# The first unit's index rows: one narrow load of five rows, spread over the partitions by TensorE, in place of five broadcast loads

**Profiler page.** The page is one execution under the profiler, slowest core; times in us unless marked ns, Lnnn a source line. Parts: engine busy times, 40 slices in busy tenths (PEclk is TensorE's granted clock), DMA queues, the critical chain, the costliest instruction groups (busy, mean ns, idle before and its releaser), DMA issues.

```text
span 406.2 us, 8453 instructions
## 1 busy us (share of the span) xinstructions
PE 376.8 (93%) x3274; PEld 368.5 (91%) x3274; DVE 209.1 (51%) x461; ACT 187.7 (46%) x417; POOL 291.2 (72%) x280
## 2 busy tenths in 40 slices
PE   0488899979999999999999999999999999999897
PEld 0487899979999999999999999999999999999786
DVE  0798848453438444582438444482428544471222
ACT  2355354436544454435553454435553454526530
POOL 4788778777777777777777777787777777777200
PEclk9998999999999999999999999999999999999999
DMA  8999356463536354443535453354525443432540
GB/s 193 242 241 241 94 126 149 101 138 80 113 81 136 100 105 107 100 122 85 119 79 132 100 101 110 92 125 91 127 71 116 122 94 99 93 88 64 142 106 20
DMA packets 81361, 47.15 MB, mean 116 GB/s; under 512 B 62833, under 2 KB 69865, under 8 KB 81321
## 3 DMA queue, kind: packets, MB, share of 16 engines
q1 hardware_dynamic: 64184, 16.78, 20.1%
q0 software_dynamic: 8704, 17.84, 18.3%
q10 hardware_dynamic: 8432, 11.98, 11.2%
HBM read 39.65 MB, written 6.93 MB: 115 GB/s over the span
## 4 chain that ended last, share of the span: by engine, by line
PE 80%; DMA 8%; issue 4%; POOL 4%; DVE 1%; ACT 1%; SPq 0%; ACTq 0%; POOLq 0%
PE psO L432 35%; PE psG L446 23%; PE psM L452 13%; PE psT L417 6%; DMA big<-in_tbl 5%; POOL E L401 4%; DMA big<-in_W_top 2%; DMA E<-in_tbl,ids_sb 1%; PE psG L508 1%; PE psO L503 1%; PE psT L503 1%; PE psM L521 1%; ACT high L643 1%; SPq L311 0%; DVE onehot L557 0%
## 5 line engine op out<-in xcount | busy, mean ns | idle before, releaser
L401 POOL DMA_INDIRECT E<-in_tbl,ids_sb x272 | 290.4, 1068 | 87.5 <-issue 80.2
L557 DVE TENSOR_SCALAR onehot<-index,numberf 125x512 fp32r<-125x512 int32 x352 | 164.3, 504 | 76.4 <-PE psO L432 74.3
L432 PE MATMUL psO<-onehot,high 125*128 125x256 f32 x704 | 184.4, 297 | 19.4 <-DVE onehot L557 18.9
L432 PE MATMUL psO<-onehot,low 125*128 125x256 f32 x704 | 176.8, 286 | 0.0
L432 PEld LDWEIGHTS psO<-onehot,high 125*128 125x128 f32 x704 | 136.7, 194 | 21.1 <-DVE onehot L557 20.1
L432 PEld LDWEIGHTS psO<-onehot,low 125*128 125x128 f32 x704 | 137.2, 195 | 0.0
L446 PE MATMUL psG<-big 128*108 128x108 f32 x1024 | 105.7, 263 | 5.3 <-issue 3.6
L446 PEld LDWEIGHTS psG<-big 128*108 128x108 f32 x1024 | 102.3, 174 | 8.7 <-issue 5.5
L684 ACT COPY big<-psG 108x432 f32<-108x432 f32 x128 | 66.3, 519 | 37.6 <-PE psG L446 36.9
L656 ACT COPY big<-psT 128x384 f32<-128x384 f32 (+1 forms) x80 | 41.9, 526 | 53.2 <-PE psT L417 52.7
L671 ACT COPY big<-psO 128x256 f32<-128x256 f32 x80 | 25.9, 376 | 52.7 <-PE psO L432 52.7
(11 more groups left out here) (34 smaller groups left out, 75.7 us busy)
## 6 DMA issues: line engine op xcount, KB each, us to landing
index<-in_ids_o ACTq DMA_DIRECT2D x40, 256.0 KB, 3.7
spread_rows<-big SPq DMA_DIRECT2D x62, 84.5 KB
E<-in_tbl,ids_sb POOLq DMA_INDIRECT x272, 2.7
big<-in_tbl SPq DMA_DIRECT2D x6, 448.0 KB
big<-in_tbl SPq DMA_DIRECT2D x4, 560.0 KB
Z<-spread_rows SPq DMA_DIRECT2D x16, 128.0 KB
spread_rows<-big SPq DMA_DIRECT2D x62, 21.1 KB
Z<-spread_rows SPq DMA_DIRECT2D x16, 47.5 KB
```

The costliest lines, as they stand in the source:

```text
L401: pool.indirect_dma_start(E[:, n % ER, :], None, tables[GATHERED[f]], bass.IndirectOffsetOnAxis(ap=ids_sb[:, t, f:f + 1], axis=0),).then_i ...
L432: last = pe.matmul(psO[kk % 2][:, a * UB:(a + 1) * UB], part[:, chunk, :], onehot[n % OR][:, a, :], start=(c == 0 and a == 0 and part is h ...
L557: dve.tensor_scalar(onehot[n % OR][:], index[kk % IR][0:VR, :, :], numbers[:, c:c + 1], None, ALU.is_equal).then_inc(onehot_ready, 1)
```

**Old kernel.**

| | before |
|---|---|
| time, median of 3 runs (range) | 407.58 us (406.87 to 408.13) |
| the profiled execution's own time / its span | 407.97 us / 406.2 us |
| TensorE matmul busy | 376.8 us (93%) |
| GpSimd busy (272 indirect DMAs of 1068 ns in the mean, in all 290.4 us) | 291.2 us (72%) |
| VectorE / ScalarE busy | 209.1 us (51%) / 187.7 us (46%) |
| moved by DMA, 15 to 32 us / 32 to 60 us | 242 GB/s / 150 GB/s |
| TensorE busy, 15 to 32 us / 60 to 110 us / 200 to 300 us | 15.21 of 17 / 47.46 of 50 / 98.98 of 100 us |
| loads of index rows | 40, 256.0 KB each |

**Reference program.**

```python
e = jnp.stack([tbl_0[ids[:, 0]], ..., tbl_26[ids[:, 26]]], axis=1)   # (2048, 27, 128)
interactions = jnp.einsum('bnd,bmd->bnm', e, e)
z = interactions[:, i, j]                                            # i, j = triu_indices(27, k=1)
h = jnp.concatenate([z, dense_ctx], axis=1)                          # (2048, 367)
h = jnp.maximum(h @ W_top1 + b_top1, 0.0)                            # 512
h = jnp.maximum(h @ W_top2 + b_top2, 0.0)                            # 256
y = h @ W_top3
```

**Patch.** The five index rows of the first unit are loaded by one DMA into five partitions (2 KB each) of a part of `big` that is not in use yet. VectorE turns them into floats and makes, from the identity, five selectors of 5 x 128; TensorE multiplies each selector with the five rows, which puts one row into all 128 partitions of a PSUM bank (five products of 512 columns, the fifth into the bank of the first once that is read), and ScalarE copies each bank into the index buffer that the broadcast load filled before. The one-hot comparison of the first unit reads these floats. From the second unit on the index rows are loaded as before.

```diff
@@ -191,6 +191,13 @@
         assert raw0 >= 2 * QUADS * GW
         raw = [big[0:VR, raw0 + n * WIDE:raw0 + (n + 1) * WIDE] for n in range(RING)]
+        first_ids = big[0:NP, 0:2 * UB].bitcast(I32)
+        first_idf = big[0:NP, 2 * UB:4 * UB]
+        spreader = big[0:NP, 4 * UB:4 * UB + NP * P].rearrange("p (k v) -> p k v", v=P)
+        assert 4 * UB + NP * P <= QUADS * GW
         W1_sb = [sb(f"W1_sb{n}", [P, K1, H1], F32R) for n in range(2)]
         W2_sb = [sb(f"W2_sb{n}", [P, C1, H2], F32R) for n in range(2)]
         W3_sb = [sb(f"W3_sb{n}", [P, C2], F32R) for n in range(2)]
@@ -225,6 +232,10 @@
         ident_ready = sem("ident_ready")
         numbers_made = sem("numbers_made")
         numbers_ready = sem("numbers_ready")
+        first_landed = sem("first_landed")
+        first_made = sem("first_made")
+        first_products = sem("first_products")
+        first_spread = sem("first_spread")
         high_ready = sem("high_ready")
         low_ready = sem("low_ready")
         w_high = sem("w_high")
@@ -262,6 +273,14 @@
         def weight_rows(c):
             return min(P, W1.shape[0] - c * P)
+        first_banks = psM + psG + psM[0:1]
+        assert NP == len(first_banks)
+        def index_loads(kk):
+            return sum(1 for n in range(NP, kk + 1) if n % IR == kk % IR)
         def o_number(i, k, c):
             return UCH * i + ch_before[k] + c
@@ -437,6 +456,8 @@
             def G(t, s):
                 if s == 0:
                     pe.wait_ge(t_copied, NT * (t + 1))
+                    if t == 0:
+                        pe.wait_ge(first_spread, NP)
                     pe.wait_ge(o_copied, UT * NP * (t // UT + 1) - (UT - 1 - t % UT))
@@ -520,6 +541,16 @@
                 for _ in range(n):
                     pe.transpose(psM[1][:, 0:P], ident[:], ident[:])
+            def spread_first(k):
+                if k == NP - 1:
+                    pe.wait_ge(first_spread, 1)
+                pe.matmul(first_banks[k][:], spreader[:, k, :], first_idf, start=True, stop=True)\
+                  .then_inc(first_products, 1)
+            pe.wait_ge(first_made, 2)
+            for k in range(NP):
+                spread_first(k)
             for step in PLAN:
                 if step[0] == "T":
                     T(*step[1:])
@@ -550,11 +581,14 @@
                     return
                 i, k, c = ONEHOTS[n]
                 kk = NP * i + k
-                if c == 0:
-                    dve.wait_ge(index_landed[kk % IR], DMA * (kk // IR + 1))
+                if c == 0 and i == 0:
+                    dve.wait_ge(first_spread, k + 1)
+                elif c == 0:
+                    dve.wait_ge(index_landed[kk % IR], DMA * index_loads(kk))
                 wait_since(dve, o_done, n - OR + 1)
                 numbers = numberf[kinds.index(pair_chunks[k])]
-                dve.tensor_scalar(onehot[n % OR][:], index[kk % IR][0:VR, :, :], numbers[:, c:c + 1], None,
+                rows = index[kk % IR][0:VR, :, :]
+                dve.tensor_scalar(onehot[n % OR][:], rows if i else rows.bitcast(F32), numbers[:, c:c + 1], None,
                                   ALU.is_equal).then_inc(onehot_ready, 1)
             def split_weights_low(n):
@@ -598,6 +632,10 @@
                     dve.tensor_copy(y_sb[:, (UNITS - 1) % 2, u * P:(u + 1) * P], f_banks[m][0:1, 0:P])\
                        .then_inc(y_ready, 1)
+            dve.wait_ge(ident_ready, 1)
+            dve.tensor_copy(spreader, ident[0:NP, 0:NP].unsqueeze(2).to_broadcast([NP, NP, P])).then_inc(first_made, 1)
+            dve.wait_ge(first_landed, DMA)
+            dve.tensor_copy(first_idf, first_ids).then_inc(first_made, 1)
             dve.wait_ge(numbers_made, len(kinds))
             for n in range(len(kinds)):
                 dve.tensor_copy(numberf[n][:], number[n][:]).then_inc(numbers_ready, 1)
@@ -632,7 +670,11 @@
         def _(act):
             def load_index(kk):
-                if kk < NP * UNITS:
+                if kk < NP:
+                    act.wait_ge(first_products, kk + 1)
+                    act.copy(index[kk % IR][:].rearrange("v a b -> v (a b)").bitcast(F32), first_banks[kk][:])\
+                       .then_inc(first_spread, 1)
+                elif kk < NP * UNITS:
                     act.dma_start(index[kk % IR][:].rearrange("v a b -> v (a b)"),
                                   ids_o[kk:kk + 1, :].to_broadcast([P, 2 * UB])).then_inc(index_landed[kk % IR], DMA)
@@ -714,6 +756,7 @@
                                 (W2_whole[:, C1 // 2:, :], W2[H1 // 2:, :].rearrange("(c p) n -> p c n", p=P))):
                     act.dma_start(to, src).then_inc(whole_landed, DMA)
+            act.dma_start(first_ids, ids_o[0:NP, :]).then_inc(first_landed, DMA)
             for kk in range(IR):
                 load_index(kk)
             split_high(0)
```

**Forecast.** Transfers were taken to pace the start, then GpSimd's gapless gathers to limit TensorE at 85.69 us. GpSimd's three terms of about 0.6 us sum to 1.8 us: 407.6 less 1.8 is 405.8 us, between 404.3 and 407.5.

**Effect.** The edit hardly moved the run time (-0.44%).

| | before | after |
|---|---|---|
| time, median of 20 runs (range) | 407.56 us (405.99 to 411.08) | 405.69 us (404.25 to 408.79) |
| ratio to before, 95% interval | | 0.9956 (0.9938 to 0.9973) |
| span of the profiled execution | 406.2 us | 403.8 us |
| first gather of GpSimd / first one-hot product of TensorE | 5.76 / 15.39 us | 4.03 / 13.03 us |
| transposes that wait for a gather, tile 2 | 85.69 us | 81.66 us |

The change makes the kernel faster by 1.9 us, 0.44%. The profiled executions differ by 2.4 us. One profile is one execution, and the times of one kernel spread over 4.5 to 5.1 us, so a term of a few tenths in it says little.

The account below looks back on a forecast made before the run.

Parts of the forecast that it names:

- TensorE would start its one-hot products 2 to 3 us earlier and that little of it would reach the end: At the kernel's start: 768 KB less ahead of the second table, 3.2 us of transfers; TensorE starts 2 to 3 us earlier.
- the added products and copies would mostly hide behind the tables: At the start: a small load, five products of 5 rows and five ScalarE copies mostly hide behind the table loads.
- TensorE would wait longer at the transposes of 85.69 us, 1.7 plus about 2 us: At tile 2's three transposes: a TensorE 3 us earlier waits 1.7 plus about 2 us, unless GpSimd is faster too.
- GpSimd's gain of 1.8 us in three terms: In GpSimd's gathers: slot waits 0.6 us, start about 0.6 us, less crowded gathers about 0.6 us; sum 1.8 us.
- waits for a free slot: GpSimd's eight waits for a transpose, beyond the 0.3 us ahead of every gather, hold about 0.6 us to be gained.
- the start: At GpSimd's start: gather indices share the transfers with three broadcast loads and should land sooner, about 0.6 us.
- gathers less crowded in the first 40 us: GpSimd's gathers in the first 40 us are less crowded after the change, gaining about 0.6 us.
- TensorE would carry any gain from there to the end: From the transposes at 85.69 us on, TensorE is busy for 99% of the time and carries any gain to the end.

**Why the prediction came out right, and which of its steps did not.**

**The main cause.** The kernel got 1.9 us faster (ratio 0.9956, interval 0.9938 to 0.9973) because GpSimd's chain of indirect gathers runs earlier: 1.73 us at its first gather and 3.3 us at the gather that TensorE waits for at about 80 us. The first gather is earlier because its indices no longer share the transfers with three broadcast loads of 256 KB issued in the same moment: they land after 2.3 us in place of 4.1. Of the 3.3 us, 1.9 come from something else, in the main one gather that ran into VectorE's work in the profiled execution before and not in the one after, and this part can differ from execution to execution. The spreading by TensorE isn't needed for the gain. In the kernel before, with nothing changed but that ScalarE waits for the gather indices before it issues the broadcast loads, the time was 405.53 us, ratio 0.9937 (0.991 to 0.9964).

**That TensorE would start its one-hot products 2 to 3 us earlier and that little of it would reach the end: right.** It started 2.36 us earlier. Before the change it already waited 1.72 us for a gather at 85.69 us, so that an earlier TensorE alone has nothing to win there. With that start held back by 2.6 us in the changed kernel the time rose by only 0.5 us (ratio 0.9968, 0.9947 to 0.9989); with GpSimd's start held back by 2.7 us the median rose by 2.8 us (ratio 1.0024, 0.9991 to 1.0057), between one half of the executions that lost about 1.1 us and another that lost nearly 5.

**That the added products and copies would mostly hide behind the tables: only in part.** ScalarE cast the first table at 9.09 us, directly behind its third copy and without a wait for the table; in the kernel before with one wait added, which has none of this work, it cast that table at 5.71 us, and TensorE started at 12.23 us in place of 13.03. The start came earlier even so, since the second and the third table were there when ScalarE came to them.

**That TensorE would wait longer at the transposes of 85.69 us, 1.7 plus about 2 us: right in kind, too large.** It waited 2.25 us. TensorE reached the place 4.56 us earlier, by more than its start, as before the change it had also run at the lower clock (0.41 us a product in place of 0.28) from 34.8 to 38.1 us, behind a wait of 1.77 us for a one-hot matrix. But the last gather landed 4.03 us earlier, far more than was forecast, so that the wait grew by only 0.53 us.

**GpSimd's gain of 1.8 us in three terms: the sum fell short, and two of the terms were wrong.** Up to the gather in question, the 51st, the profiled pair shows 81.24 less 77.92, 3.3 us:

- waits for a free slot, forecast at 0.6 us: 0.56 us, right;
- the start, forecast at about 0.6 us: 1.73 us, three times as much. The prediction took the shared transfers for a slight delay of the indices, and they had nearly doubled their time;
- gathers less crowded in the first 40 us, forecast at 0.6 us: the wrong sign and the wrong mechanism. The first 34 gathers took 0.9 us more in sum, not less. What lengthens a gather from 0.94 us to as much as 3.5 is VectorE's one-hot work, not the transfers: in the trace after the change, 24 of the 27 gathers that took over 1.25 us ended 0.12 us behind the end of a one-hot comparison (21 of 24 before it), and with TensorE's start held back two gathers waited in this way for a whole row of six, 3.47 and 3.48 us. That more of this work now falls on the early gathers, since VectorE starts earlier too, would explain the sign; it was not tried by itself. The Trainium skill, SBUF — State Buffer, section "A bandwidth-pool intuition that's wrong (but worth ruling out)", says of a DMA issued by GpSimd beside a VectorE copy that it was measured as blocked until the copy ends, plus about 115 ns; the traces here agree, with 0.12 us, for comparisons in place of copies;
- a term that the prediction didn't have: the 35th to the 50th gather took 1.9 us less in sum. Most of it is one gather, the 38th, which took 3.14 us before the change, beside eight one-hot comparisons in a row from 61.32 us on, and 0.94 us after it. Before, then after:

```profile
61.46 3.14 POOL L401 DMA_INDIRECT E<-in_tbl,ids_sb  x1 [0.31 <-issue]
```

```profile
60.33 0.94 POOL L420 DMA_INDIRECT E<-in_tbl,ids_sb  x1 [0.30 <-issue]
```

**That TensorE would carry any gain from there to the end: this step failed.** The transposes started 4.03 us earlier (3.3 us by the start of the gather, 0.7 us because it landed 3.69 us behind its start in place of 4.41), and 2.5 us arrived. The loss of 1.5 us lies in the transposes and the 20 products behind the wait; from the pair products on, the gain was carried (317.0 and 317.2 us to the end). Behind the wait of 2.25 us the granted clock was 0.70 in the mean from 81.0 to 86.6 us, so that most of the stretch ran at the lower level, 1.2 GHz, and 20 products took 3.74 us in place of 2.39. Behind the wait of 1.72 us before the change they ran at the full 2.4 GHz. With TensorE's start held back it was 3.83 us behind a wait of 2.24 us, with both starts held back 2.38 us behind one of 1.36 us. The length of the wait alone doesn't settle it: in the kernel before with one wait added TensorE waited 2.39 us and kept the full clock, and before the change a wait of 1.77 us at 34.48 us was followed by the lower one.

So that the forecast of 405.8 us came so near the 405.69 measured is luck in part: the gain of the gathers was taken too small, a loss to the clock was left out, and the two errors cancel. What can't be said is how the gain parts between the earlier start and the gathers' luck with VectorE: with both starts held back as late as before the time was 406.67 us (ratio 0.998, 0.9957 to 1.0004), about half of the gain by the median, and by the interval anything from none to all of it. In the profiled execution of that kernel the first gather was 0.2 us later than before the change and the 51st still 2.0 us earlier, without a gather of 3.1 us on the way. Of the eight kernels profiled, three have such a gather between the 35th and the 50th (before the change, with GpSimd's start held back, and with the broadcast loads put back) and five do not.

**What to carry to other kernels.**

Two engines that are both busy without a gap can still have an order: look in the trace for the one wait between them (here one row of 1.7 us in 406), and sum the chain of the engine that is waited for, from its first instruction on. Before a load is taken out of a crowded start, look at what was issued beside it and try it a place later: here one added wait gave what new transfers, five products and five copies gave. An earlier producer is not free either: it makes the wait ahead of the slower chain longer, and TensorE can lose its clock behind such a wait, as it did here behind one of 2.25 us (20 products in 3.74 us in place of 2.39).

**What the runs showed of the hardware that was not expected.**

- A load of 136 KB took 4.1 us with three broadcast loads of 256 KB issued within the same microsecond, and 2.3 us with the same three issued 0.6 us behind it. At a crowded start it counts who is first.
- A gather's time goes by where in VectorE's work it falls: 0.94 us alone, and 1.28, 1.62, 1.89 or 3.47 us beside one-hot work, nearly always with its end 0.12 us behind the end of a comparison. One such coincidence was worth 2.2 us between the two profiled executions (3.14 against 0.94 us). With GpSimd's start held back, the 12 runs fell into two groups, 406.13 to 407.79 and 410.15 to 412.15 us, and the one profiled, of the upper group, had two gathers of 3.5 us; a median of such a kernel can lie where none of its executions does.
- Spreading one row over 128 partitions by a product with 5 rows and 512 columns took TensorE 1.71 us (two records, which start 0.86 us apart; ScalarE's copies of the banks start at 5.19, 6.90 and 8.61 us). TensorE was busy with these from 3.1 to 12.0 us, and the one-hot products behind them still ran at the lower clock until 16.8 us (0.41 us a product, then 0.28).
